# A fractional-Fourier block on one core: written-out turns, a packed inverse real transform, an earlier root and store

## The chip, the cores and the metric

One core of a Trainium2 chip runs the whole program in one launch. The metric is the device time of that launch in microseconds (us); lower is better. All data are float32.

## The reference

`x` has 8 images of 192 channels, 128x128 pixels. Two residual layers follow each other:

- Layer 0: `x + project_out(gelu(x1) * x2)`, where a 1x1 convolution to 510 channels, a 2x2-patch FFT weighting and a depthwise 3x3 convolution make x1 and x2.
- Layer 1: the normalised image goes through a 1x1 convolution to 48 channels, which split into three times 16. Cut to what matters here:

```python
x_0, x_05, x_1 = x1[:, :16], x1[:, 16:32], x1[:, 32:48]
Fre = frft2d(x_05, 0.5)                    # fractional transform: two complex 128x128 products
mag, pha = abs(Fre), angle(Fre)
mag_out = c1x1(c3x3(mag * mask1) * mask1 + c1x1(mag * mask2) * mask2); pha_out = c1x1(pha)
ifrft = abs(frft2d(mag_out * exp(1j * pha_out), -0.5))
fre = rfft2(x_1)                           # 128 x 65 complex
mo, po = c1x1(abs(fre)), c1x1(angle(fre))
x_1o = irfft2(mo * exp(1j * po), s=(128, 128))
x_0o = c1x1(x_0)
out = x + c1x1(concat([x_0o, ifrft, x_1o]))
```

## The kernel before

The program has stages one after the other: group statistics, layer 0, the norm's coefficients, `layer1_in` (the 1x1 convolution to 48 channels, which writes channels 16 to 47 to `x1_scratch` and 0 to 15, already convolved, to `cat_scratch`), `layer1_planes`, and `layer1_out`. The change lies in `layer1_planes` alone. It handles the transforms of all 8 images and, beside them, the output product of images 0 to 5 and of half of image 6; `layer1_out` does the rest.

**Work of one image in `layer1_planes`.**
- `forward`: 32 planes c (16 fractional, 16 real Fourier). Each is `first` (product into `ps_a`), a copy on ScalarE (ACT) into `tb` (L1401), `second` (product into `ps_b`), and a copy on VectorE (DVE) into `ri` (L1637). TensorE (PE) runs `first` of plane n+1 ahead of `second` of plane n; two buffers each.
- polar form: on ACT absolute values (L1408, L1409), arctangent (L1413), squares (L1417), root (L1423); on DVE the 18 steps of `polar`. The semaphore `pol_a` tells of the root.
- `store_polar`: four DMAs from SP's queue take magnitude and angle to DRAM (L1147, L1148); `load_mix` reads them back, regrouped by blocks of rows, into `gm` and `mp` (L1160 to L1164). Before it loads, it waits for the stores (L1152), for the mixing of the image before (L1156), and for the store of an earlier inverse's result (`cat_out`, L1158), because `po`, where the inverse collects its result, is the same memory as `gm`.
- `mixed`: 24 groups of products on PE (L1363), taken by ACT (L1484). Groups 16 to 19 are the 3x3 convolution (9 taps each, on `mp`); `select` on DVE puts them into the box (L1689), and groups 20 to 23 follow.
- `angle`: 12 steps on DVE, with cosine and sine on ACT, make `z = mag * (cos, sin)`; the last (L1601) tells `ang_v`. `regroup` on SP stores `z` and loads it back by planes.
- `inverse`: 32 planes again. Planes 0 to 15 are complex (128x128); `second`'s result is squared on ACT (L1465) and added on DVE (L1667) into `po`. Planes 16 to 31 are the inverse real transform: `z` holds 65 columns of real and imaginary part, `first` (L1341) makes a 65x256 result from two products of 256 columns, and `second` (L1347) multiplies its real and imaginary half, each with 65 rows, by `inv2` in two products of 128 columns; DVE copies the result into `po` (L1670). At the very end ACT takes the root of the first 16 planes in `po` (L1474) and tells `inv_a`, and `store_cat` on SP stores all 32 planes with one DMA (L1169).

**Blocks.** The output product of image m runs in 16 blocks of 8 rows, interleaved with the transforms: `block_first` (two products 48x128 by 512 columns on two row halves of PE, L1274), two additions on DVE (L1610), `block_second` (two products 48x64, L1284), one addition (L1616). GpSimd (POOL) loads and stores the blocks with its own DMAs (L1221 to L1231), three blocks ahead, over four buffers. The dictionaries ON_MIXED, ON_INVERSE, ON_FORWARD and ON_LAST say after which step each block comes: 0 and 1 in `mixed`, 2 to 9 in `inverse`, 10 to 15 in `forward`.

**Order.** Every engine walks through `turns` (L1087): the turns of the first images and of the last two are written out; the turn for i = 3, 4, 5, 6 is a hardware loop, `with eng.Fori(3, nb - 1) as i` (L1100), with this body:

```python
forward(i + 1, i * 64, i - 1, i - 3)        # with angle steps of image i-1, blocks 10..15 of image i-3
mixed(i, i + 1, i - 2)                      # with polar steps of image i+1, blocks 0, 1 of image i-2
inverse(i - 1, i * 64 + 32, i + 1, i - 2)   # with polar steps 9..17 of image i+1, blocks 2..9
```

SP's loop body (L1195) is load_mix(i), regroup(i-1), load_planes(i+2), store_polar(i+1), store_cat(i-1); POOL's loop is over images. A turn of this text is one pass of forward, mixed, inverse on PE.

## Time and profile before

| | us |
|---|---|
| median of 3 runs | 7905.91 (7903.74 to 7933.82) |
| the profiled execution's own time | 7880.46 |
| its span, first to last instruction | 7878.9 |
| PE busy | 6473.6 (82%) |
| DVE busy | 2755.7 (35%) |
| ACT busy | 2281.6 (29%) |
| POOL busy | 1623.5 (21%) |

`layer1_planes` takes the last quarter: its first transform starts 5944.4 us after the span's start and it ends at 7740.8. Times below count from the span's start. A PE record of a float32 product comes twice for each product of the program, so 4 records are two products.

### The profile page before, as it was taken

The page shows a single profiled execution, that of the slowest core. Times are in us where ns is not written, and L with a number is a line of the kernel's source. Part 1 is how long each engine was busy: PE and PEld are TensorE (multiplying, and loading weights), DVE is VectorE, ACT ScalarE, POOL GpSimd, SP SyncE. Part 2 cuts the span into 40 slices and gives each one's busy share as a digit, 9 for nine tenths or more (in the row PEclk, how much of TensorE's full clock was granted, in tenths as well). Part 3 has the DMA queues.
Part 4 walks back from the last instruction along what each step waited for, and adds up shares of the span by engine and source line. Part 5 has one row for each costly group of instructions (what it writes and reads, how often), then busy time and mean ns, then how long its engine had stood idle before and what let it go on. Part 6 is the DMA issues. An engine that isn't in the chain of part 4 may idle for free. (4 is left out here: it accounts for less than half of the span.)

```text
span 7878.9 us, 208536 instructions
## 1 busy us (share of the span) xinstructions
PE 6473.6 (82%) x86718; PEld 3399.7 (43%) x86718; DVE 2755.7 (35%) x4762; ACT 2281.6 (29%) x4814; POOL 1623.5 (21%) x2950
## 2 busy tenths in 40 slices
PE   0299999989989989999998998997674688877667
PEld 0044444445444444444444544543113455444333
DVE  7622222222222222222222222222004777666434
ACT  0133333333333323333333333332122333333210
POOL 0022222222222222222222222221000013333330
PEclk9999999999999999999999999998777899889778
DMA  8699989989989989998998998998993358777768
GB/s 351 215 227 228 231 200 226 232 200 232 230 208 228 229 204 233 227 228 199 230 233 203 235 231 214 235 238 191 286 285 74 85 144 233 222 213 211 215 195 272
DMA packets 1105773, 1727.92 MB, mean 219 GB/s; under 512 B 206334, under 2 KB 866607, under 8 KB 1082191
## 3 DMA queue, kind: packets, MB, share of 16 engines
q1 hardware_dynamic: 936846, 1210.91, 63.9%
q0 software_dynamic: 160320, 459.05, 21.4%
q10 hardware_dynamic: 7616, 44.05, 1.7%
q8 instruction: 709, 11.62, 0.7%
q14 instruction: 282, 2.30, 0.1%
HBM read 600.61 MB, written 293.86 MB: 114 GB/s over the span
## 5 line engine op out<-in xcount | busy, mean ns | idle before, releaser
L403 POOL DMA_DIRECT2D gp<-gq x2112 | 1138.4, 558 | 4298.3 <-DVE gq L678 3548.7
L471 PE MATMUL ps_cv<-pa,mats 32*32 32x260 f32 x67584 | 1674.9, 394 | 361.7 <-issue 176.1
L495 PE MATMUL ps_out<-gp,wout 128*128 128x256 f32 (+1 forms) x8448 | 1520.5, 389 | 10.3 <-issue 9.7
L678 DVE TENSOR_TENSOR gq<-ps_cv,gq 128x260 f32<-128x260 f32 (+1 forms) x2176 | 754.8, 409 | 2088.7 <-PE ps_cv L471 2067.6
L471 PEld LDWEIGHTS ps_cv<-pa,mats 32*32 32x32 f32 x67584 | 873.2, 104 | 1246.4 <-issue 1033.8
L495 PEld LDWEIGHTS ps_out<-gp,wout 128*128 128x128 f32 (+1 forms) x8448 | 1066.0, 165 | 467.3 <-issue 247.1
L446 PE MATMUL ps_in<-xs,wcur 128*128 128x512 f32 x2048 | 1101.0, 659 | 33.3 <-DVE bcur L720 24.6
L582 ACT ACTIVATE gq<-ps_cv 128x260 f32<-128x260 f32 (+1 forms) x2176 | 645.5, 384 | 1387.2 <-PE ps_cv L471 1383.3
L559 ACT ACTIVATE ha<-ps_in,bcur 128x512 f32<-128x512 f32 x1024 | 650.5, 688 | 1241.6 <-PE ps_in L449 1241.6
L692 DVE TENSOR_TENSOR xr<-ps_out,xr 128x512 f32<-128x512 f32 (+2 forms) x400 | 270.7, 677 | 1682.8 <-PE ps_out L495 1660.5
L449 PE MATMUL ps_in<-xs,wcur 64*128 64x512 f32 x2048 | 602.7, 663 | 0.5 <-issue 0.5
L446 PEld LDWEIGHTS ps_in<-xs,wcur 128*128 128x128 f32 x2048 | 357.1, 194 | 544.7 <-issue 455.1
L572 ACT COPY pa<-pa 128x520 f32<-128x520 f32 x512 | 300.2, 634 | 847.8 <-PE ps_cv L471 832.9
L850 PE MATMUL ps<-yin,w1cur 96*48 96x512 f32 x1024 | 309.6, 773 | 142.1 <-DMA yin<-y_scratch 142.1
L1401 ACT COPY tb<-ps_a 128x256 f32<-128x256 f32 (+1 forms) x512 | 187.2, 370 | 684.3 <-PE ps_a L1322 366.5
L1231 POOL DMA_DIRECT2D out<-by x312 | 194.7, 628 | 741.0 <-DVE by L1616 724.4
L449 PEld LDWEIGHTS ps_in<-xs,wcur 64*128 64x128 f32 x2048 | 155.6, 186 | 425.5 <-issue 425.4
L1221 POOL DMA_DIRECT2D by<-y_scratch x312 | 178.3, 573 | 558.4 <-DMA cat_scratch<-gm 452.3
L67 DVE BATCH_NORM_STATS2 st_stats<-st_x 128x6 f32<-128x512 f32 x384 | 231.0, 678 | 54.2 <-DMA st_x<-x 49.6
L1363 PE MATMUL ps_c<-gm,mix 128*128 128x512 f32 (+1 forms) x320 | 156.8, 628 | 111.1 <-DMA mp<-polar_scratch 63.7
L98 PE MATMUL norm_ps<-flat,fold 128*128 128x16 f32 x2 | 0.6, 368 | 301.1 <-PEq L50 301.1
L850 PEld LDWEIGHTS ps<-yin,w1cur 96*48 96x48 f32 x1024 | 81.1, 157 | 369.8 <-issue 369.8
(158 smaller groups left out, 4477.0 us busy)
## 6 DMA issues: line engine op xcount, KB each, us to landing
pa<-ha SPq DMA_DIRECT2D x2048, 130.0 KB
gp<-gq POOLq DMA_DIRECT2D x2048, 130.0 KB
pa<-ha SPq DMA_DIRECT2D x2048, 129.5 KB
st_x<-x SPq DMA_DIRECT2D x32, 3072.0 KB, 9.7
yin<-y_scratch SPq DMA_DIRECT2D x32, 3072.0 KB, 45.3
xs<-x SPq DMA_DIRECT2D x128, 512.0 KB
xr<-x SPq DMA_DIRECT2D x120, 512.0 KB
y_scratch<-xr SPq DMA_DIRECT2D x120, 512.0 KB, 6.8
```

The lines of the kernel that those rows point to most:

```text
L67: last = nc.vector.bn_stats(stats[:, (i * chunks + c) * 6:(i * chunks + c + 1) * 6], xin[p][:, c * 512:(c + 1) * 512])
L403: pool.dma_start(gp[q][:, 2 * c + n, pos, 0:w], gq[pos:P:4, c, 4 * n:4 * n + 4, 0:w]).then_inc(g_in[c], 16)
L446: nc.tensor.matmul(out[h], wcur[:, 0, k, :], v, start=True, stop=False, skip_group_check=True)
L449: mm = nc.tensor.matmul(out[h], wcur[Q * h:Q * h + Q, 1, k, :], v, start=False, stop=True, skip_group_check=True)
L471: mm = nc.tensor.matmul(ps_cv[i][B * j:B * j + B, 0:w], mats[B * i:B * i + B, dr, 8 * k + u, :], pa[B * i:B * i + B, k, u, dr * W:dr * W + w],
L495: mm = nc.tensor.matmul(out[at, lo * n:(lo + 1) * n].rearrange("p (r qy w) -> p r qy w", qy=1 if tail else 2, w=PC), wout[:, a, P:P + Q] i ...
L559: ins = nc.scalar.activation(dst, ps_in[h][:].rearrange("p (r f w) -> p r f w", f=4, w=PC), ACT.Identity, bias=bcur[:, k:k + 1])
L572: ins = nc.scalar.copy(pa[:, k, :, 0:W], pa[:, k, :, UNIT:SLOT])
L582: ins = nc.scalar.activation(gq[:, c, 4 * n + i, 0:w], ps_cv[i][:, 0:w], ACT.Gelu)
L678: ins = nc.vector.tensor_tensor(g, ps_cv[i][:, 0:w], g, ALU.mult)
L692: nc.vector.tensor_tensor(v, p, v, ALU.add).then_inc(added, 1)
L850: mm = nc.tensor.matmul(ps[c][at:at + C1, :], w1cur[:, h, :], yin[q][:, h, lo + c * 512:lo + (c + 1) * 512], start=(h == 0), stop=(h == 1) ...
```

## The change

1. The loop `Fori(3, nb - 1)` in `turns`, SP's loop and POOL's loop over images become Python loops: every turn is written out in the instruction stream.
2. The inverse real transform is packed. At its column 64, three small DVE operations (16 numbers in each of 128 partitions, through a new tile `swap`) put (-imag, real) in place of (real, imag) at the end of angle step 11. `first` then makes real parts of columns 0 to 63 in output rows 0 to 63 and imaginary parts of columns 1 to 64 in rows 64 to 127: four products of 128 columns, each 64 weight columns wide, in two column halves of PE. ACT copies 128x128 in place of 65x256. `second` is one product of 128 rows and 128 columns with a packed `inv2`.
3. The root of `po` moves from behind the inverse to behind its 28th copy (`c == 27`), just after the root of the polar form.
4. `store_cat` stores the first 16 planes once `inv_a` tells, the other 16 once `inv_v` tells: two DMAs and two waits in place of one. All waits on `cat_out` count 32 for each image in place of 16.
5. Blocks move: three in `mixed` (0 to 2; the first product of block 0 stands ahead of the wait for `gm`), seven in `inverse` (3 to 9), six in `forward`; the last inverse has its blocks after other steps, the last of them after step 30.

```diff
@@ -1020,7 +1020,8 @@
...
         inv1 = sb("inv1", [P, 2, 2 * SIDE])
-        inv2 = sb("inv2", [HALFW, 2, SIDE])
+        inv2 = sb("inv2", [P, SIDE])
+        swap = sb("swap", [P, 16])
         mix = sb("mix", [P, 13, P])
...
@@ -1078,10 +1079,9 @@
-        ON_MIXED = {0: 0, 2: 1}
-        ON_INVERSE = {1: 2, 5: 3, 9: 4, 13: 5, 17: 6, 21: 7, 25: 8, 29: 9}
-        ON_FORWARD = {3: 10, 8: 11, 13: 12, 18: 13, 23: 14, 28: 15}
-        ON_LAST = {n: k - 2 for n, k in ON_INVERSE.items()}
+        ON_INVERSE = {2: 3, 6: 4, 10: 5, 14: 6, 18: 7, 22: 8, 28: 9}
+        ON_FORWARD = {4: 10, 8: 11, 14: 12, 18: 13, 24: 14, 29: 15}
+        ON_LAST = {2: 0, 6: 1, 10: 2, 14: 3, 18: 4, 22: 5, 26: 6, 30: 7}
         LATER = 2
...
@@ -1097,7 +1097,7 @@
...
             inverse(1, 160, 3, 0)
-            with eng.Fori(3, nb - 1) as i:
+            for i in range(3, nb - 1):
                 forward(i + 1, i * 64, i - 1, i - 3)
...
@@ -1154,7 +1154,7 @@
...
                         sp.sem_inc(turn, 1)
-                        sp.wait_ge(cat_out, i * 16)
+                        sp.wait_ge(cat_out, i * 32 - 16)
                         sp.sem_inc(turn, 1)
...
@@ -1164,9 +1164,13 @@
...
                 def store_cat(i):
                     sp.wait_ge(inv_a, i + (1 + SEED))
                     sp.sem_inc(turn, 1)
-                    sp.dma_start(cat[i].rearrange(by_row)[:, 16:48], po).then_inc(cat_out, 16)
+                    sp.dma_start(cat[i].rearrange(by_row)[:, 16:32], po[:, 0:16, :]).then_inc(cat_out, 16)
+                    sp.wait_ge(inv_v, i + (1 + SEED))
+                    sp.sem_inc(turn, 1)
+                    sp.dma_start(cat[i].rearrange(by_row)[:, 32:48], po[:, 16:32, :]).then_inc(cat_out, 16)
...
@@ -1192,7 +1196,7 @@
...
-                with sp.Fori(1, nb - 2) as i:
+                for i in range(1, nb - 2):
...
@@ -1207,7 +1211,7 @@
...
                 store_cat(nb - 1)
-                sp.wait_ge(cat_out, nb * 16 + 16)
+                sp.wait_ge(cat_out, nb * 32 + 16)
...
@@ -1241,16 +1245,16 @@
...
-                            pool.wait_ge(cat_out, m * 16 + 48)
+                            pool.wait_ge(cat_out, m * 32 + 80)
...
-                pool.wait_ge(cat_out, 32)
+                pool.wait_ge(cat_out, 48)
...
-                with pool.Fori(1, nb - 2) as m:
+                for m in range(1, nb - 2):
...
@@ -1336,21 +1340,32 @@
...
                     def first(c, out):
-                        n, at, w = (SIDE, c * SIDE, ifrac) if c < 16 else (HALFW, FRAC + (c - 16) * HALFW, inv1)
+                        if c < 16:
+                            for k in range(2):
+                                mm = nc.tensor.matmul(out[:, 0:256], z[:, k, c * SIDE:(c + 1) * SIDE], ifrac[:, k, :], start=(k == 0), stop=(k == 1))
+                            return mm
+                        at = FRAC + (c - 16) * HALFW
                         for k in range(2):
-                            mm = nc.tensor.matmul(out[0:n, 0:256], z[:, k, at:at + n], w[:, k, :], start=(k == 0), stop=(k == 1))
+                            for h in range(2):
+                                mm = nc.tensor.matmul(out[HI * h:HI * h + HI, 0:SIDE], z[:, k, at + h:at + h + HI], inv1[:, k, h * SIDE:(h + 1) * SIDE], start=(k == 0), stop=(k == 1), skip_group_check=True)
                         return mm
                     def second(c, out):
-                        n, w, cols = (P, ifrac, 256) if c < 16 else (HALFW, inv2, SIDE)
-                        for k in range(2):
-                            mm = nc.tensor.matmul(out[:, 0:cols], tb[c % 2][0:n, k * SIDE:(k + 1) * SIDE], w[:, k, :], start=(k == 0), stop=(k == 1))
-                        return mm
+                        if c < 16:
+                            for k in range(2):
+                                mm = nc.tensor.matmul(out[:, 0:256], tb[c % 2][:, k * SIDE:(k + 1) * SIDE], ifrac[:, k, :], start=(k == 0), stop=(k == 1))
+                            return mm
+                        return nc.tensor.matmul(out[:, 0:SIDE], tb[c % 2][:, 0:SIDE], inv2[:], start=True, stop=True)
...
+                    if m is not None:
+                        block_first(m, 0)
                     pe.wait_ge(gm_in, i * 96 + (96 + 16))
...
@@ -1365,6 +1380,8 @@
...
                         group(j, [(11, gm[:, 1, j * 512:(j + 1) * 512])])
+                        if m is not None and j == 1:
+                            block_second(m, 0)
                     for j in range(4):
...
@@ -1372,13 +1389,16 @@
...
                     pe.wait_ge(mix_v, i * 5 + (1 + SEED))
+                    if m is not None:
+                        block_first(m, 1)
                     for j in range(4):
                         group(16 + j, [(tap, mp[:, 4 * j + tap // 3:4 * j + tap // 3 + 4, tap % 3:tap % 3 + BOX]) for tap in range(9)])
-                        if m is not None:
-                            if j in ON_MIXED:
-                                block_first(m, ON_MIXED[j])
-                            if j - 1 in ON_MIXED:
-                                block_second(m, ON_MIXED[j - 1])
+                        if m is not None and j == 0:
+                            block_second(m, 1)
+                        if m is not None and j == 1:
+                            block_first(m, 2)
+                        if m is not None and j == 2:
+                            block_second(m, 2)
                     for j in range(4):
...
@@ -1391,14 +1411,14 @@
...
-                def copy_between(base, rows, then):
+                def copy_between(base, columns, then):
...
                         act.wait_ge(pass2, base + (n - 1 + SEED))
-                        m = rows(n)
-                        nc.scalar.copy(tb[n % 2][0:m], ps_a[n % 2][0:m, 0:256]).then_inc(between, 1)
+                        w = columns(n)
+                        nc.scalar.copy(tb[n % 2][:, 0:w], ps_a[n % 2][:, 0:w]).then_inc(between, 1)
                         if n > 0:
...
@@ -1436,7 +1456,7 @@
...
-                    copy_between(base, lambda n: P, then)
+                    copy_between(base, lambda n: 2 * SIDE, then)
                     act.wait_ge(taken, base + (32 + SEED))
...
@@ -1468,11 +1488,11 @@
...
                                 root(early)
-
-                    copy_between(base, lambda n: P if n < 16 else HALFW, then)
-                    act.wait_ge(inv_v, i + (1 + SEED))
-                    nc.scalar.activation(po[:, 0:16, :], po[:, 0:16, :], ACT.Sqrt).then_inc(inv_a, 1)
-
+                        if c == 27:
+                            act.wait_ge(taken, base + (16 + SEED))
+                            nc.scalar.activation(po[:, 0:16, :], po[:, 0:16, :], ACT.Sqrt).then_inc(inv_a, 1)
+                    copy_between(base, lambda n: 2 * SIDE if n < 16 else SIDE, then)
                 def mixed(i, early, m):
...
@@ -1598,7 +1618,16 @@
...
                         dve.wait_ge(ang_a, i * 2 + (2 + SEED))
-                        v.tensor_tensor(w, a, mo[:, 0, :], ALU.mult).then_inc(ang_v, 1)
+                        mark(v.tensor_tensor(w, a, mo[:, 0, :], ALU.mult))
+                        linked()
+                        re, im = (z[:, k, FRAC + HALFW - 1:ALL:HALFW] for k in range(2))
+                        mark(v.tensor_copy(swap[:], re))
+                        linked()
+                        mark(v.tensor_scalar(re, im, -1.0, None, ALU.mult))
+                        linked()
+                        v.tensor_copy(im, swap[:]).then_inc(ang_v, 1)
...
@@ -1660,7 +1689,7 @@
...
-                    dve.wait_ge(cat_out, i * 16 + 16)
+                    dve.wait_ge(cat_out, i * 32 + 16)
...
@@ -1693,21 +1722,29 @@
...
+                    if m is not None:
+                        add_first(m, 0)
                     dve.wait_ge(gm_in, i * 96 + (96 + 16))
...
                     v.tensor_tensor(mp[:, 0:18:17, 1:BOX + 1], mp[:, 0:18:17, 1:BOX + 1], msk[:, 0:18:17].unsqueeze(2).broadcast_to([P, 2, BOX]), ALU.mult).then_inc(mix_v, 1)
+                    if m is not None:
+                        add_second(m, 0)
                     form(0, 1, 2, 3, 4)
+                    if m is not None:
+                        add_first(m, 1)
                     select(0)
-                    between_steps(0, m, {0: ON_MIXED[0]})
+                    if m is not None:
+                        add_second(m, 1)
                     form(5, 6)
                     select(1)
-                    between_steps(LATER, m, {0: ON_MIXED[0]})
+                    if m is not None:
+                        add_first(m, 2)
                     form(7, 8)
                     select(2)
-                    between_steps(0, m, {0: ON_MIXED[2]})
+                    if m is not None:
+                        add_second(m, 2)
                     select(3)
-                    between_steps(LATER, m, {0: ON_MIXED[2]})
...
@@ -1757,7 +1794,7 @@
...
-    inv2 = np.stack([twice * cos[:HALFW], -twice * sin[:HALFW]], 1) / N**2
+    inv2 = np.concatenate([twice[:N // 2] * cos[:N // 2], -twice[1:N // 2] * sin[1:N // 2], cos[N // 2:HALFW]]) / N**2
...
```

## Rows read from the trace of the kernel before

**Rows 1.** Windows, loop's turns: length; busy PE, PEld, DVE, ACT, POOL; clock, DMA share.

```profile
6532.40:6725.70 193.30, 169.71 (x690) 102.30 (x689) 141.57 (x149) 68.89 (x115) 74.68 (x128) 0.96 0.83 234
6725.70:6936.20 210.50, 172.47 (x688) 105.04 (x688) 141.33 (x150) 69.25 (x115) 73.07 (x128) 0.90 0.77 216
6936.20:7150.50 214.30, 171.68 (x688) 104.04 (x688) 141.19 (x149) 69.05 (x115) 74.32 (x128) 0.90 0.76 212
7150.50:7363.40 212.90, 172.99 (x689) 104.59 (x688) 141.31 (x150) 69.27 (x115) 73.65 (x128) 0.91 0.73 204
```

**Rows 2.** Timeline of PE where the turns of the loop begin: start, length, work, [idle before].

```profile
6529.49 1.03 PE L1341 MATMUL ps_a<-inv,z 128*65 128x256 f32 x4
6530.36 0.61 PE L1347 MATMUL ps_b<-inv,tb 65*128 65x128 f32 x4
6530.90 1.08 PE L1284 MATMUL ps_d<-bc,w2o 48*64 48x512 f32 x4
6531.90 0.71 PE L1347 MATMUL ps_b<-inv,tb 65*128 65x128 f32 x4
6532.45 1.03 PE L1322 MATMUL ps_a<-frac,xp 128*128 128x256 f32 x4
6535.26 1.81 PE L1328 MATMUL ps_b<-frac,tb 128*128 128x256 f32 x4 [1.78 <-ACT tb L1401]
...
6738.22 2.08 PE L1322 MATMUL ps_a<-frac,xp 128*128 128x256 f32 x4 [12.54 <-issue]
...
6951.71 2.08 PE L1322 MATMUL ps_a<-frac,xp 128*128 128x256 f32 x4 [15.55 <-issue]
```

**Rows 3.** Timeline of PE where `mixed` begins in four turns.

```profile
6412.16 2.08 PE L1363 MATMUL ps_c<-gm,mix 128*128 128x512 f32 x2 [9.90 <-DMA mp<-polar_scratch]
...
6605.77 2.07 PE L1363 MATMUL ps_c<-gm,mix 128*128 128x512 f32 x2 [5.25 <-DMA mp<-polar_scratch]
...
6817.24 3.78 PE L1363 MATMUL ps_c<-gm,mix 128*128 128x512 f32 x4 [7.57 <-ACT mo L1484]
...
7450.68 5.61 PE L1363 MATMUL ps_c<-gm,mix 128*128 128x512 f32 x9 [35.85 <-DMA mp<-polar_scratch]
```

**Rows 4.** Timeline of SP's queue: first polar store in three turns; store and load.

```profile
6348.40 0.37 SPq L1147 DMA_DIRECT2D polar_scratch<-t  x1
...
6528.90 0.37 SPq L1147 DMA_DIRECT2D polar_scratch<-t  x1
...
6546.21 3.53 SPq L1169 DMA_DIRECT2D cat_scratch<-gm  x1
6566.69 0.68 SPq L1160 DMA_DIRECT2D gm<-polar_scratch  x1
...
7359.53 0.36 SPq L1147 DMA_DIRECT2D polar_scratch<-t  x1
```

**Rows 5.** Timeline of ACT, end of an inverse in the loop.

```profile
7142.48 1.28 ACT L1423 ACT_TABLE_LOAD   x1
7143.78 2.78 ACT L1423 ACTIVATE t<-t 128x3088 f32<-128x3088 f32 x1
...
7150.95 1.91 ACT L1474 ACTIVATE gm<-gm 128x2048 f32<-128x2048 f32 x1 [2.11 <-DVEq L1679]
```

**Rows 6.** Groups of instructions: count, busy us, mean ns of one.

```profile
L446 PE MATMUL ps_in<-xs,wcur 128*128 128x512 f32 x2048 | 1101.0, 659 | 33.3 <-DVE bcur L720 24.6
...
L850 PE MATMUL ps<-yin,w1cur 96*48 96x512 f32 x1024 | 309.6, 773 | 142.1 <-DMA yin<-y_scratch 142.1
```

**Rows 7.** Groups between 5400 and 7879 us: a small DVE copy.

```profile
L892 DVE COPY b1cur<-b1all 112x1 f32 x8 | 1.1, 143 | 0.0
```

**Rows 8.** Timelines of PE and of SP's DMAs, the stage's end.

```profile
7727.00 0.71 PE L1347 MATMUL ps_b<-inv,tb 65*128 65x128 f32 x4
...
7730.13 0.38 SPq L1169 DMA_DIRECT2D cat_scratch<-gm  x1
7740.81 0.36 SPq L929 DMA_DIRECT2D w<-w2T  x1
```

## The prediction

> **What bounds the kernel now.** I read the page first, then windows over `layer1_planes`, then PE's timeline where one pass ends and the next begins, then SP's DMAs. The change touches only `layer1_planes`, so its gain has to come from that quarter of the span. The four loop turns [rows 1] do the same work: PE 170 to 173 us, DVE 141, ACT 69, DMA engines 73 to 83% busy. They don't take the same time: the first, i = 3, takes 193.3 us, the others 210.5, 214.3 and 212.9. What differs is how the turn begins [rows 2]. The first is entered by falling through: `forward` starts at 6532.45, directly behind the last product of `inverse`. The three others are entered by the jump back, and PE stands 12.5 and 15.6 us (the third is alike, 14.5) before the first product, with no release recorded ("issue"), and then runs slowly: the same two products take 2.08 us in place of 1.03.
>
> The second bound shows once that pause is absent [rows 3]: at 6605.77 `mixed` starts after a wait of 5.25 us for the DMA into `mp`, the last of `load_mix`. In a turn with the pause it doesn't wait for the load; ACT holds it instead (7.57 us). The load belongs to a chain that starts when the polar root of the previous pass ends [rows 4]: stores issued from 6528.9, the store of `po` at 6546.2, the load at 6566.7, `mixed` at 6605.8. From the first store, right behind the root, to `mixed` is 76.9 us, of which PE's `forward` fills some 67. In the pass ahead of the loop, with no block traffic yet, `mixed` starts at 6412.2 with the first polar store issued at 6348.4 (64 us); in the tail, with the regrouping in the queue, it is 7359.5 to 7450.7 (91 us). So PE bounds the turns with a jump, and the DMA chain bounds the one without.
>
> **1. Every turn written out.** Three jumps go. I price this by the turn that has none, not by the pause: 17.2 + 21.0 + 19.6 = 57.8 us [rows 1]. That is more than the three pauses (42.6), since the slow restart and ACT's wait in `mixed` go with them, and it already contains the 5.25 us wait for the load that comes in their place. The jumps of SP and POOL lie in waits: 0. The price of written-out code is bounded by the turns before i = 3 and after i = 6, which are written out already and show no such pause. The Trainium skill (Runtime: NRT & Kernel Launch, Instruction fetch mechanics) says that a taken branch out of the window breaks the sequential prefetch and costs a fetch; the rows agree in kind, it gives no time.
>
> **2. Packed inverse real transform.** A 256-column record takes 0.87/4 = 0.217 us (6529.49 to 6530.36 [rows 2]), so a 128-column one 0.108. A plane c >= 16 is now 4 x 0.217 + 4 x 0.108 = 1.30 us. New: `first` is 8 records of 128 columns in two column halves. Do the halves run side by side? L850 does it so: 0.302 us a record against 0.538 for the full-width L446, both 512 columns [rows 6]. The clock differs in the two stages, and not in L850's favour (granted 0.76 of full speed there), so I take a full factor of two: 4 x 0.108 = 0.43. `second` is 2 x 0.108 = 0.22. The price is the switch between half-width and full-width products, twice a plane. Around a block [rows 2], 6530.36 + 0.43 leaves 0.11 us to 6530.90, and 6530.90 + 0.86 leaves 0.14 to 6531.90: 0.25 for both. A plane becomes 0.90, saving 0.40. The bounds are 0.65 (switches free) and -0.25 (halves one after the other, switches paid). The Trainium skill (TensorEngine Tiling, Key Properties) says that a change of tiling mode drains TensorE. The trace's 0.25 us for both is such a drain at this size.
>
> Not all of it arrives. ACT runs two squares of 2.78 us and a root behind copies 20, 22 and 28. PE now fills that time today with planes of 1.30 and a block; shorter planes leave 0.3 and 0.9 us open. Up to the root 12 planes save 12 x 0.40 - 1.2 = 3.6 us (2.6 in the inverse without blocks, where the squares are uncovered).
>
> Three small DVE operations behind angle step 11: 0.143 us for the nearest [rows 7], with their links some 0.7 us. They sit before DVE's last copy of `forward`, so before ACT's absolute values. In a turn bound by the load that is mostly hidden; I charge 0.4 a turn.
>
> **3. Root of `po` at c = 27.** Today it runs 1.91 us behind the inverse [rows 5] and `forward`'s second product waits 1.78 [rows 2]. That goes. In its place ACT is busy 1.28 + 2.78 + 1.91 us at copy 28, and PE's wait there (about 1 us today) grows to about 3.2. Both lie behind the polar root and inside the load chain's time, `forward` having about 5 us of room: 0 in the loop.
>
> **4. Store in two DMAs.** On SP both halves queue behind the four polar stores, which take 17 us to issue, so `inv_a` and `inv_v` have long told and the added wait holds nobody; who would wait is `load_mix` and the regrouping behind it. One more DMA: +0.5 us, part of the chain below. At the end of the stage it counts, see 6.
>
> **5. Blocks.** A block costs PE about 2.3 us with its switches. One goes from `inverse` to `mixed`. Its first product stands ahead of the wait for `gm`, so it is free, and the second costs 1.1; with DVE's `select` a little later I put +1.3 in `mixed`, -2.3 ahead of the root.
>
> **The loop turn.** Root to `mixed` today 76.9, `mixed` to root 193.3 - 76.9 = 116.4. The second becomes 116.4 + 1.3 - 2.3 - 3.6 + 0.4 = 112.2. The first grows: the same bytes in less time raise the DMA share from 0.83 [rows 1] to about 0.86, and there is one more DMA; I take 78.3, nearest to the loop's own row, with 64 (no block traffic) and 91 (the tail) as bounds. Turn: 190.5, that is 2.8 less, four times: 11.2.
>
> **6. Head and tail.** The two inverses before the loop: 2.6, and 3.6 + 2.3 - 1.3 = 4.6: 7.2. Tail: `mixed` of image 7 +1.3; the inverse of image 6 has no squares: 16 x 0.40 + 2.3 - 0.5 = 8.2 less; the swap +0.7, on the path here; the last inverse 6.4 - 1.0 = 5.4 less. The end [rows 8]: the root ends at 7730.0, the store is issued at 7730.1, and the stage ends 10.6 us later. The root at the end (2.4 with its wait) goes, half the bytes remain; then the last block (POOL's stores, after step 30) ends last, some 8.3 us behind the last product (PE 1.1, DVE 0.7, then POOL's stores) against 7740.8 - 7727.7 = 13.1 now: 4.8 less. Tail: 16.4.
>
> **Sum.** 57.8 + 11.2 + 7.2 + 16.4 = 92.6 us. The profiled execution's own 7880.5 becomes 7788; the median of the runs shown is 25.4 us above that execution, so by it 7905.9 - 92.6 = **7813 us**.
>
> **The rivals.**
> - *The load chain gives the loop's gain back.* With the turns denser, stores, loads and POOL's blocks contend more, and root to `mixed` goes to the tail's 91 us. Four turns lose 4 x (91 - 78.3) = 51 us: 7864. For it: `mixed` waits for the load already at 193.3. Against: that turn had a DMA share of 0.83, and the new needs little more. Chance 0.14.
> - *Packing gives nothing.* If the halves of a 128-row product run one after the other, a plane costs 1.55: 0.65 more than forecast, on 12 planes in six inverses and 16 in two, some 68 us: 7881. For it: no row shows 128 rows by 64 columns in halves. Against: L850 with 96 rows. 0.07.
> - *The switch, slower than before.* 256 switches are added in the eight inverses. If each drained longer, because a full product with 128 rows must leave before a half starts, the gain is gone at 0.125 + 92.6/256 = 0.49 us each, and at 0.8 us the kernel takes 7813 + 256 x 0.675 = 7986. Against: the switches around blocks cost 0.11 and 0.14. 0.04. The Trainium skill's rule on the mode switch (TensorEngine Tiling, Key Properties) names no time and so leaves this open; the trace has only the short ones.
> - *The jump's pause returns.* The pause was fetching; written-out code needs as much fetched once, and a stall now and then would keep the turns at 205 us or more: 4 x 14.5 = 58 less gain, 7871. Against: no pause in the turns written out today. 0.06.
>
> **How the numbers follow.** The forecast has 0.69, and its own range is 7785 to 7840: switches free (-0.25 x about 110 = -27) below; +6 us a turn in the chain above. The range for 8 in 10 is 7780 to 7868: it takes in the load chain's rival; a chain at its lower bound of 64 us would need POOL's blocks gone, so it adds only the last 5 us below. 0.5% of this kernel is 39.5 us, about what a measurement can tell from no change: faster means under 7866. Faster: 0.69 + most of the chain's 0.14 = 0.80. Within 0.5% (the rest of it, packing, the returned pause): 0.14. Slower: 0.04 for the switch and 0.02 for a chain longer still: 0.06.
>
> **What would show it.** No "issue" gap over 1 us between L1347 and L1322; four turns of 188 to 194 us; `mixed` starting on a wait for `mp`, 76 to 80 us behind the polar root; L1341's `inv` records in pairs and a plane of 0.9 us between planes 24 and 27; ACT's two roots back to back behind one table load; a wait of about 3 us at plane 29; the stage's end some 8 us behind the last product. The prediction is wrong if the turns stay above 200 us, or if planes take 1.3 us or more.

## The result, and the profile after

The changed kernel takes 7828.66 us (median of 4 runs, 7828.41 to 7834.35), the kernel before 7904.82 (4 runs, 7901.52 to 7933.82): a ratio of 0.9898 with a 95% interval of 0.9875 to 0.992, which is 63 to 99 us less. (The medians alone give 0.9904, or 76 us.) The forecast of 7813 is 16 us too low, and the time lies inside its range. The profiled execution took 7828.87 us, its span is 7826.9. The one of before took 7880.46, 24 us under its median, so the two profiled executions differ by 52 us only.

The stage is compared by itself below, because the stages ahead of it, which no edit touches, vary: `layer1_planes` starts between 5926 and 5967 us in the fourteen profiles of this study, at 5944 before and at 5966 after. The stage takes 1722.1 us (5966.3 to 7688.4) against 1796.4: 74 us less, close to the 76 of the medians, while all other stages together took 22 us more (6104.8 against 6082.5). So the agreement of 74 with 76 is no closer than that scatter. Head 588.1 to 584.2, the four turns 831.0 to 782.7, tail 377.4 to 355.2 (cut at first products of `forward`). These are the turns, by the windows that answer to [rows 1], with the same columns:

```profile
6550.50:6745.40 194.90, 167.97 (x722) 99.42 (x721) 141.61 (x152) 67.36 (x115) 72.77 (x129) 0.92 0.84 233
6745.40:6950.10 204.70, 170.79 (x722) 101.22 (x721) 141.63 (x152) 67.27 (x115) 74.30 (x129) 0.90 0.80 222
6950.10:7136.40 186.30, 165.60 (x722) 98.41 (x721) 141.74 (x152) 67.27 (x115) 74.93 (x127) 0.94 0.86 241
7136.40:7333.20 196.80, 164.70 (x724) 96.57 (x723) 141.60 (x152) 68.23 (x116) 76.32 (x130) 0.92 0.77 222
```

They were to be alike, 188 to 194 us. They are 186 to 205, one of them over the 200 us that the prediction named as a sign of being wrong, and PE is busy less than before (669 us in the four in place of 687) while the spread is larger: something else than PE sets them.

PE's timeline answers to [rows 2]: three products of two packed planes, then the end of an inverse and the start of a turn.

```profile
6732.66 0.66 PE L1353 MATMUL ps_a<-inv,z 128*64 128x128 f32 x8
6733.25 0.49 PE L1361 MATMUL ps_b<-inv,tb 128*128 128x128 f32 x2
6733.67 0.66 PE L1353 MATMUL ps_a<-inv,z 128*64 128x128 f32 x8
...
6740.73 0.79 PE L1361 MATMUL ps_b<-inv,tb 128*128 128x128 f32 x2 [1.93 <-ACT tb L1421]
...
6744.41 1.23 PE L1361 MATMUL ps_b<-inv,tb 128*128 128x128 f32 x4
6745.43 1.91 PE L1326 MATMUL ps_a<-frac,xp 128*128 128x256 f32 x4
```

From one `first` to the next is 6733.67 - 6732.66 = 1.01 us: the halves do run side by side (8 records in 0.59 us with the switch, where one after the other would take 8 x 0.108 = 0.87, an estimate). `forward` follows the inverse with no gap, and so it does in all four turns. The wait of 1.93 us is that for ACT's roots at plane 29.

ACT's timeline, against [rows 5]: one table load, the polar root, the root of `po`.

```profile
6734.65 1.28 ACT L1443 ACT_TABLE_LOAD   x1
6735.95 2.78 ACT L1443 ACTIVATE t<-t 128x3088 f32<-128x3088 f32 x1
6738.63 1.89 ACT L1493 ACTIVATE gm<-gm 128x2048 f32<-128x2048 f32 x1
```

PE's timeline in the second turn, from the end of `forward` on, and then the same place of the fourth, against [rows 3]:

```profile
6793.17 2.08 PE L1278 MATMUL ps_d<-bc,w2o 48*128 48x512 f32 x4 [4.92 <-DMA bc<-cat_scratch]
...
6810.36 2.08 PE L1278 MATMUL ps_d<-bc,w2o 48*128 48x512 f32 x4 [7.25 <-DMA bc<-cat_scratch]
...
6816.89 0.71 PE L1332 MATMUL ps_b<-four,tb 128*128 128x130 f32 x4
6820.90 1.13 PE L1278 MATMUL ps_d<-bc,w2o 48*128 48x512 f32 x4 [3.29 <-issue]
6821.95 3.36 PE L1378 MATMUL ps_c<-gm,mix 128*128 128x512 f32 x4
...
6881.48 2.93 PE L1345 MATMUL ps_a<-ifrac,z 128*128 128x256 f32 x6 [7.04 <-DMA z<-back_scratch]
...
7206.15 2.08 PE L1278 MATMUL ps_d<-bc,w2o 48*128 48x512 f32 x4 [12.49 <-DMA bc<-cat_scratch]
7215.32 2.08 PE L1378 MATMUL ps_c<-gm,mix 128*128 128x512 f32 x2 [7.09 <-DMA mp<-polar_scratch]
```

So the load into `mp` is what `mixed` waits for in the fourth turn alone. In the other three PE waits for transfers earlier: for the input of blocks 14 and 15 (`bc`, 12.2 us together in the second turn), and in the second for `z` as well. In the fourth PE had waited 12.5 us for block 0's input just ahead of that, so there the block ahead of `mixed` and the load are both late. SP's queue in the second turn, against [rows 4]: first polar store, the two stores of `po`, the load.

```profile
6738.89 0.37 SPq L1147 DMA_DIRECT2D polar_scratch<-t  x1
...
6748.92 8.35 SPq L1170 DMA_DIRECT2D cat_scratch<-gm  x1
6757.39 4.69 SPq L1173 DMA_DIRECT2D cat_scratch<-gm  x1
6772.98 0.64 SPq L1160 DMA_DIRECT2D gm<-polar_scratch  x1
```

The load is issued 34.1 us behind the first store, against 37.8 in [rows 4], and `mixed` begins 83.4, 83.1, 77.0 and 83.5 us behind it in the four turns.

The stage's end, from PE's, SP's and POOL's timelines, against [rows 8]:

```profile
7674.00 1.07 PE L1288 MATMUL ps_d<-bc,w2o 48*64 48x512 f32 x4
...
7675.25 0.38 SPq L1173 DMA_DIRECT2D cat_scratch<-gm  x1
7688.40 0.36 SPq L929 DMA_DIRECT2D w<-w2T  x1
...
7676.41 1.65 POOL L1235 DMA_DIRECT2D out<-by  x3 [4.65 <-DVE by L1645]
```

The end comes 14.3 us behind the last transform's product (which ends at 7674.07), not 8.3, and 13.1 before.

### The profile page after: what moved, and what is told of

Read it like the earlier page. It is cut to its first block and busy times, and to the rows that moved or that the text cites. A ratio compares the mean times of both kernels' runs of the same rounds, so it can differ in the third digit from the quotient of the medians.

```text
span 7826.9 us, 206496 instructions
## 1 busy us (share of the span) xinstructions
PE 6437.9 (82%) x86974; PEld 3362.1 (43%) x86974; DVE 2758.6 (35%) x4786; ACT 2267.5 (29%) x4814; POOL 1626.5 (21%) x2950
## 5 line engine op out<-in xcount | busy, mean ns | idle before, releaser
L1332 PE MATMUL ps_b<-frac,tb 128*128 128x256 f32 x512 | 139.7, 397 | 110.8 <-ACT tb L1421 99.0
```

## The experiments

Twelve runs in three sets of four, each set on one chip with its own runs of the kernel before (medians 7891.88, 7896.29 and 7887.88 us). The changed kernel itself was run with the kernel before only, not in these sets, so variants are set against it by their ratios. The ratios are taken over all runs and differ from those of the medians by up to 0.002 (loops_kept: 0.9909, by medians 0.9890). "Stage" and "turns" are of the profiled execution: from the first transform to the end, and the sum of the four turns, taken from the end of one inverse to the end of the next (before_shifted's first turn thus holds the increments).

| kernel | time, us (range) | ratio to before (95%) | stage | turns |
|---|---|---|---|---|
| before | 7904.82 (7901.52-7933.82) | 1 | 1796.4 | 830.8 |
| after | 7828.66 (7828.41-7834.35) | 0.9898 (0.9875-0.992) | 1722.1 | 782.5 |
| only_unroll | 7833.53 (7812.57-7859.34) | 0.993 (0.9906-0.9954) | 1762.4 | 798.6 |
| loops_kept | 7804.79 (7780.06-7837.8) | 0.9909 (0.9882-0.9936) | 1710.9 | 777.9 |
| unpacked | 7837.53 (7822.36-7857.38) | 0.9934 (0.9912-0.9957) | 1751.7 | 800.5 |
| old_blocks | 7814.92 (7812.82-7851.52) | 0.9923 (0.9894-0.9952) | 1730.1 | 786.0 |
| early_root | 7777.96 (7772.17-7800.04) | 0.9851 (0.9808-0.9894) | 1701.8 | 761.3 |
| late_store | 7802.4 (7788.8-7807.78) | 0.9869 (0.9828-0.991) | 1713.8 | 769.4 |
| halves_apart | 7816.22 (7806.47-7835.27) | 0.9892 (0.9848-0.9937) | 1727.9 | 778.2 |
| before_shifted | 7890.87 (7870.08-7907.36) | 0.9985 (0.9963-1.0006) | 1800.4 | 833.9 |
| last_early | 7802.39 (7792.92-7811.34) | 0.9885 (0.9863-0.9906) | 1716.6 | 779.5 |
| block0_inside | 7803.07 (7793.03-7813.67) | 0.9882 (0.9861-0.9902) | 1731.7 | 788.8 |
| combined | 7814.03 (7786.55-7861.33) | 0.9908 (0.9871-0.9944) | 1737.5 | 800.4 |
| combined_loops | 7789.25 (7779.55-7816.13) | 0.9873 (0.9843-0.9902) | 1718.7 | 790.5 |

The intervals reach 16 to 35 us to either side, so variants of the changed kernel can hardly be told from each other by time. Their stage lengths are one execution each, in which the turns differ by up to 18 us among themselves; what is read below is which wait stands where. The profiled execution of loops_kept, 7780.06 us, was the fastest of its four, and the one of only_unroll, 7843.95, is 10 us over its median.

**only_unroll**: the kernel before with the three loops written out.

```diff
-            with eng.Fori(3, nb - 1) as i:
+            for i in range(3, nb - 1):
-                with sp.Fori(1, nb - 2) as i:
+                for i in range(1, nb - 2):
-                with pool.Fori(1, nb - 2) as m:
+                for m in range(1, nb - 2):
```

> The kernel before with its three loops (turns, SP, POOL) written out and nothing else. Theory of the prediction: the pause behind a jump goes and the turns 4 to 6 become like turn 3, 57.8 us less: 7904.8 - 58 = 7847. Rival: denser turns make the load chain or the block loads longer, and the gain is given back in part: 7865 to 7885. No 'issue' gap over 1 us at the start of forward in either.

The time fits the theory: 58 us less by the medians, 36 to 74 by the interval. The profile doesn't: the stage is 34 us shorter, and the turns go from 830.8 to 798.6, 32 us, where the first term of the sum had 57.8. They are 197 to 205 us long, not 193.3. PE's timeline, the start of `mixed` in three of them:

```profile
6603.72 2.07 PE L1363 MATMUL ps_c<-gm,mix 128*128 128x512 f32 x2 [16.13 <-DMA mp<-polar_scratch]
6801.66 2.07 PE L1363 MATMUL ps_c<-gm,mix 128*128 128x512 f32 x2 [17.04 <-DMA mp<-polar_scratch]
7007.73 2.07 PE L1363 MATMUL ps_c<-gm,mix 128*128 128x512 f32 x2 [25.15 <-DMA mp<-polar_scratch]
```

`forward` itself now takes 61 us, since it no longer waits for a block's input, and the time appears at `mixed`: 80.8, 81.5, 89.6 and 82.1 us behind the root, where 76.9 was taken from the one undisturbed turn of [rows 4].

**loops_kept**: the changed kernel with the three loops back (the diff above, reversed).

> The changed kernel with the three loops back (packing, root, stores and blocks stay). If the pauses alone are the main gain: three pauses of 12 to 16 us come back, less what waits absorb, so 7829 + 35 to 55 = 7864 to 7884, loop turns of 205 to 210. If the other parts carried the gain: within 15 us of 7829.

The theory of the pauses, 7864 to 7884, missed. Neither the time nor the stage is worse than the changed kernel's: with the other parts in, writing the turns out gives nothing that can be measured. By the two intervals it could still be worth up to some 36 us here (an estimate), but not 57.8. PE's timeline where its three jumps end (only the second has a gap ahead of it):

```profile
6702.38 1.62 PE L1326 MATMUL ps_a<-frac,xp 128*128 128x256 f32 x4
...
6897.15 2.07 PE L1326 MATMUL ps_a<-frac,xp 128*128 128x256 f32 x4 [5.92 <-issue]
...
7085.88 1.12 PE L1326 MATMUL ps_a<-frac,xp 128*128 128x256 f32 x4
```

The pause is 0, 5.9 and 0 us where it was 12.5, 15.6 and 14.5. The count of instruction packets in the DMA view of each turn is 6, none, 9 and 1 here, and 6, 9, 9 and 9 in the kernel before: the pause and the packets come and go together, with the same jump.

**before_shifted**: the kernel before with 128 semaphore increments in PE's stream ahead of its loop, so that the loop's code stands elsewhere in memory.

```diff
+            for _ in range(pad):
+                eng.sem_inc(o_pe, 1)
             with eng.Fori(3, nb - 1) as i:
```

> The kernel before (loops kept) with 128 more semaphore instructions on PE ahead of the loop, which only shift the loop's body in the instruction stream. If the pause behind a jump is the same for every jump: stage 1796 and three pauses of 12 to 16 us. If it depends on where the body lies against the 16 KB blocks in which code is fetched (the changed kernel with its loops had pauses of 0, 6 and 0 and fetched nothing in one turn): fewer fetches or shorter pauses, stage 1796 - 20 to 40; or longer ones.

All three pauses at the jump are gone (a gap of 18.6 us stands once where the increments run), and the kernel is not faster: 0.9985. The three turns behind a jump are 19 us shorter together, and the increments cost as much once. The windows of the three turns behind a jump, from `forward` to `forward`:

```profile
6772.40:6978.10 205.70, 172.84 (x690) 104.02 (x689) 141.39 (x149) 69.07 (x115) 73.81 (x128) 0.93 0.79 220
6978.10:7185.60 207.50, 173.81 (x690) 104.77 (x689) 141.43 (x149) 69.29 (x115) 74.03 (x128) 0.92 0.79 218
7185.60:7391.00 205.40, 172.12 (x690) 103.75 (x688) 141.26 (x149) 69.14 (x115) 73.49 (x128) 0.93 0.75 211
```

PE's timeline in the first of them: the turn's first product, its second, and `mixed`.

```profile
6772.36 1.03 PE L1324 MATMUL ps_a<-frac,xp 128*128 128x256 f32 x4
6777.26 1.34 PE L1330 MATMUL ps_b<-frac,tb 128*128 128x256 f32 x4 [3.88 <-ACT tb L1403]
...
6859.61 2.93 PE L1365 MATMUL ps_c<-gm,mix 128*128 128x512 f32 x3 [7.57 <-ACT mo L1486]
```

A turn without PE's pause is 205 to 208 us, only 5 to 8 less than the 210 to 214 of [rows 1]. ACT still jumps (3.9 us late), two block inputs are 6.1 and 4.7 us late in `forward`, and `mixed` stands 7.57 us behind ACT. So of the 12 to 16 us of a pause, about half had hidden waits that now show.

**unpacked**: the changed kernel with the inverse real transform, ACT's copy and angle step 11 as before.

```diff
-                        for k in range(2):
-                            for h in range(2):
-                                mm = nc.tensor.matmul(out[HI * h:HI * h + HI, 0:SIDE], ...)
+                        for k in range(2):
+                            mm = nc.tensor.matmul(out[0:n, 0:256], z[:, k, at:at + n], w[:, k, :], ...)
```

> The changed kernel with the inverse real transform as it was (two 256-column products, two of 65 rows, a 65x256 copy, no swap). By the prediction's terms packing is worth 3.6 us in each loop turn and 2.6 + 3.6 + 5.9 + 5.4 outside, 32 us: 7861. Rival: the turns are bound by block loads in forward, packing buys nothing inside them, and 10 to 15 us at most outside: 7839 to 7844.

The stage is 29.6 us longer, the inverses of the turns 71.9, 71.8, 72.3 and 68.9 us against 65.9, 65.9, 68.8 and 63.9: packing is worth about what it was priced at (32 us in the expectation). The time, 0.9934 against 0.9898, agrees. By groups of instructions between 6200 and 7700 us, `first` and `second` unpacked (the first two rows, in that kernel) and packed:

```profile
L1345 PE MATMUL ps_a<-inv,z 128*65 128x256 f32 x512 | 137.5, 392 | 0.0
L1351 PE MATMUL ps_b<-inv,tb 65*128 65x128 f32 x512 | 82.8, 287 | 18.4 <-ACT tb L1412 16.9 <-DVE gm L1681 1.3
```

```profile
L1353 PE MATMUL ps_a<-inv,z 128*64 128x128 f32 x1024 | 89.0, 297 | 0.0
L1361 PE MATMUL ps_b<-inv,tb 128*128 128x128 f32 x256 | 65.7, 346 | 22.8 <-ACT tb L1421 12.9 <-DVE gm L1699 8.2 <-DVE gm L1696 1.1
```

PE is busy 65.6 us less with them, over 128 planes, and waits 4.4 us more for ACT and DVE.

**halves_apart**: `first` with its two loops exchanged, so that the two halves of one k no longer follow each other.

```diff
-                        for k in range(2):
-                            for h in range(2):
+                        for h in range(2):
+                            for k in range(2):
```

> The changed kernel with the two column halves of the packed inverse's first product in the other order: both products of one half, then both of the other. If the halves ran side by side only because neighbouring products lie in different halves, a plane goes from 1.00 to 1.43 us, 104 to 128 planes, stage 1722 + 40 to 50. If TensorE overlaps them in any order: stage within 5 us of 1722.

The inverses are 66.0, 66.0, 66.0 and 68.2 us: the order doesn't matter (in the last of them PE waited 4.6 us for `z`).

**old_blocks**: the changed kernel with the block steps of before (two in `mixed`, eight in `inverse`).

```diff
-        ON_INVERSE = {2: 3, 6: 4, 10: 5, 14: 6, 18: 7, 22: 8, 28: 9}
+        ON_MIXED = {0: 0, 2: 1}
+        ON_INVERSE = {1: 2, 5: 3, 9: 4, 13: 5, 17: 6, 21: 7, 25: 8, 29: 9}
```

> The changed kernel with the blocks at the steps of before (two in mixed, eight in inverse). By the prediction's terms the move is worth 1.0 us a turn: 7829 + 6 = 7835. Rival, from the trace after: in the turns 3 to 5 the first product of block 0 stands ahead of mixed, waits there 3.3 us for DVE and runs 1.1 us, so without it mixed begins 4 us sooner behind forward: 7829 - 3 x 4 + 6 = 7823 or less.

The inverses are 69.8 to 70.9 us again, `mixed` comes 75.7 to 80.0 us behind the root in place of 77 to 83.5, and the turns are together about as long (786.0 against 782.5). The stage is 8 us longer, where the theory had 6 and the rival at least 6 less; one profile can't tell such a difference. Part 5 moves a block's time and, as far as these runs show, little else.

**late_store**: parts 3 and 4 undone, the root of `po` behind the inverse and one store.

```diff
-                        if c == 27:
-                            act.wait_ge(taken, base + (16 + SEED))
-                            nc.scalar.activation(po[:, 0:16, :], po[:, 0:16, :], ACT.Sqrt).then_inc(inv_a, 1)
+                    act.wait_ge(inv_v, i + (1 + SEED))
+                    nc.scalar.activation(po[:, 0:16, :], po[:, 0:16, :], ACT.Sqrt).then_inc(inv_a, 1)
```

> The changed kernel with the root of po behind the inverse and one store of 32 planes, as before. Prediction's terms: 0 in the loop, some 2 us in the head, and at the end 2.4 us of root and half a store more, less what the last block costs there: stage 1722 + 2 to 6. If the root behind the inverse holds forward again (1.8 us a turn, and forward is on the path in three turns): 1722 + 8 to 12.

Both expectations had a longer stage; it is 8 us shorter. The time is not over the changed kernel's either (0.9869 against 0.9898), and the end is 14.4 us behind the last product, as there. Parts 3 and 4 as they stand give nothing that can be measured.

**early_root**: the root of `po` at `c == 17`, and its 16 planes stored ahead of the polar stores.

```diff
-                        if c == 27:
+                        if c == 17:
...
+                    store_root(i - 1)
                     store_polar(i + 1)
                     store_cat(i - 1)
```

> The changed kernel with the root of po behind copy 18 in place of 28 (c == 17), and the store of its 16 planes ahead of the polar stores on SP; the other 16 stay behind them. If the chain root to mixed (83 us in three of four turns) is made longer by the stores of po in it, 1 MB leaves it: chain 77 to 79, stage 4 to 7 us a turn shorter, some 25 us in all (stage 1722 to about 1697), 7803 by the median. Rival: the block loads in forward bind, the chain has slack, and the same bytes only move: stage within 6 us of 1722.

The fastest run here: 7777.96 us, ratio 0.9851. `mixed` comes 83.2, 69.2, 79.7 and 76.2 us behind the root, on average 4.7 less than in the changed kernel, and the stage is 20 us shorter, as the theory had it (25), not the rival (within 6). That it beats the kernel before is sure. That it beats the changed one isn't: the intervals overlap (0.9894 against 0.9875), and so does the one of late_store, run in the same set with the root at its old place (0.9869, 0.9828 to 0.991). PE's timeline in its third turn: what a shorter chain leaves.

```profile
6962.56 2.08 PE L1283 MATMUL ps_d<-bc,w2o 48*128 48x512 f32 x4 [10.51 <-DMA bc<-cat_scratch]
6968.77 2.07 PE L1383 MATMUL ps_c<-gm,mix 128*128 128x512 f32 x2 [4.14 <-DMA mp<-polar_scratch]
```

**last_early**: the blocks of the last inverse after earlier steps.

```diff
-        ON_LAST = {2: 0, 6: 1, 10: 2, 14: 3, 18: 4, 22: 5, 26: 6, 30: 7}
+        ON_LAST = {1: 0, 4: 1, 8: 2, 12: 3, 15: 4, 18: 5, 21: 6, 24: 7}
```

> The changed kernel with one dictionary altered: the blocks of the last inverse come after steps 1, 4, 8, 12, 15, 18, 21 and 24 in place of 2 to 30. Theory: behind the last product the stage waits for GpSimd, whose store of the last block is issued 3 us behind it, lands some 7 us later and is followed by a drain of 3.4 us (stage's end 14.3 us behind the last product). With that block six steps earlier the second store of po, landed 9.6 us behind the last product, ends last: the end comes 10 to 11 us behind it, and the stage is some 4 us shorter, too little to show in the median. Rival: the half store and the barrier set the end by themselves: it stays at 13 to 14.5 us. The prediction on record had 8.3.

Timelines of POOL, PE and SP at the stage's end:

```profile
7649.88 1.65 POOL L1235 DMA_DIRECT2D out<-by  x3 [3.43 <-DVE by L1645]
...
7654.89 1.23 PE L1361 MATMUL ps_b<-inv,tb 128*128 128x128 f32 x4
...
7656.60 0.38 SPq L1173 DMA_DIRECT2D cat_scratch<-gm  x1
7662.98 0.36 SPq L929 DMA_DIRECT2D w<-w2T  x1
```

The last block's store is now issued 6 us ahead of the end of the last transform's product instead of 2.3 behind it, and the end comes 6.9 us behind that product: more than was expected. It was POOL's block that set the end. The store of `po` lands sooner too, 6.4 us from issue to the end at the most.

**block0_inside**: block 0's first product behind the first four groups of `mixed`, its second behind groups 4 to 7 (DVE's additions likewise).

```diff
-                    if m is not None:
-                        block_first(m, 0)
                     pe.wait_ge(gm_in, i * 96 + (96 + 16))
...
+                    if m is not None:
+                        block_first(m, 0)
                     for j in range(4):
                         group(4 + j, ...)
+                    if m is not None:
+                        block_second(m, 0)
```

> The changed kernel with the first product of block 0 moved from ahead of the wait for gm to behind the first four groups of mixed, its second product behind groups 4 to 7. In the changed kernel mixed starts 4.4 us behind forward in three turns of the loop, of which 3.3 are a wait of block 0's first product for VectorE's addition of block 15. Theory: that wait holds mixed while the load has landed, so mixed now starts 0 to 1 us behind forward in the turns whose load is not late; a block inside mixed costs 1.1 more there; net 2 to 3 us a turn less, 8 to 12 in the stage, at the edge of what three rounds tell. Rival: the load lands so late that mixed waits for mp in place of the block, 3 to 4 us, and the turns stay as long or grow by 1 us each.

**combined**: early_root, block0_inside and last_early together; no other edit.

> The changed kernel with three edits together: root of po behind copy 17 and its store ahead of the polar stores (early_root), block 0 inside mixed (block0_inside), the last inverse's blocks earlier (last_early). Each edit worth what its own profile gives: the stage at 1685 to 1695 us, against 1702 with the early root alone and 1722 in the changed kernel, and the time 7755 to 7775. Rival: what is taken from one wait goes to the next, the block loads of GpSimd or the load of z: the stage at 1700 or more, time as with the early root alone, 7778, or above.

Neither edit gave what its theory had. block0_inside: the stage is 10 us longer, not 8 to 12 shorter; in two of its four turns `mixed` starts right behind `forward`, in the other two it waits 3.3 and 4.9 us for `mp`, as its rival had it. combined: it took 7814.03 us, not 7755 to 7775; the stage at 1737.5 is over the 1700 of its rival, but the reason is not one that either theory named. `mixed` does start without the 4.4 us in all four turns, and is longer for it: 64 us, and 58 to 64 in block0_inside, against 52.5. The timelines of combined say why; DVE at the end of `forward`, then ACT, then PE:

```profile
6807.96 3.37 DVE L1626 TENSOR_TENSOR z<-mo 128x3088 f32<-128x3088 f32 x1
6811.36 0.17 DVE L1631 COPY swap<-z 128x16 f32<-128x16 f32 x1
...
6812.47 0.28 DVE L1671 COPY ri<-ps_b 128x130 f32<-128x130 f32 x1
...
6812.79 2.78 ACT L1433 ACTIVATE t<-ri 128x3088 f32<-128x3088 f32 x1 [5.11 <-DVE ri L1671]
6815.47 2.76 ACT L1434 ACTIVATE t<-ri 128x3088 f32<-128x3088 f32 x1
...
6818.86 3.38 PE L1381 MATMUL ps_c<-gm,mix 128*128 128x512 f32 x4 [7.78 <-ACT mo L1509]
```

The last product of `forward` ends at 6809.36, but DVE copies it at 6812.47 only, behind angle step 11 with its three small operations and the addition of block 15. ACT takes its absolute values of 2.78 and 2.76 us after that copy, and only then a group of `mixed`; PE has two buffers, so it gets no further than two groups until 6818.86, 9.5 us behind the end of `forward`. In the changed kernel that point is at 6827.1, 9.5 us behind 6817.6 too: the 4.4 us ahead of `mixed` lie inside it. Block 0 was free there. Inside, it costs its own 2.1 us, 3.0 for which its neighbour's second product waits for DVE, and slower products behind the two waits (18 records take 7.83 us, elsewhere 5.71): from that point to the end of `mixed` it is 54.4 us against 47.3.

**combined_loops**: combined with the three loops kept as hardware loops; no other edit.

> The kernel combined, with the three loops kept as hardware loops. Theory from the runs so far: once the other parts are in, the pause at the jump is mostly absent (0, 5.9 and 0.1 us in the loops_kept run, where it was 12.5 to 15.6 before), and what is left of it fills waits for the load: time within 15 us of combined. The prediction on record, by which written-out turns are worth 57.8 us, gives 7815 to 7835; the 34 us that the unrolling alone was worth in the kernel before give 7790 to 7810.

7789.25 us against 7814.03 for combined (0.9873 against 0.9908, intervals overlapping). That is 25 us less, where the theory had 15 either way, and the prediction's 57.8 us more is out: by the two intervals writing the turns out is worth at most some 10 us here (an estimate). Again it shows no gain beside the other parts. PE's gaps at the three jumps are 0.1, 6.8 and none, by the same timeline as in loops_kept.

## Why the prediction was right, and where its split was not

The sum, 92.6 us, is 18 more than the stage's 74.3 and 16 more than the medians' 76; the interval of the ratio, 63 to 99 us, holds all three. So the time bears the total out, and only the profiles speak on the split. Part of the hit is luck: the other stages alone differ by 38 us among the profiles (6067.6 to 6105.4), more than the 28 us from the forecast to an end of its range, and the whole gain was had with the loops in place too (step 1). By its own steps:

1. **Every turn written out, 57.8 us: too large by the profiles, and no term of its own beside the other parts.** It priced the turn "by the turn that has none", 193.3 us. Alone the edit gives 32 us in the turns (only_unroll), since such turns take 197 to 205 when they follow each other: the wait for `mp` grows from the 5.25 us of [rows 3] to 16 to 25. The time of only_unroll, 58 us less by the medians, would bear the term out, so what the edit is worth alone isn't settled. The turn of 193.3 followed turns with less block traffic, and its load may have found a quieter queue; that last link is argued, not shown. On top of the other parts the edit shows no gain (loops_kept, combined_loops): there most pauses were gone with the loops in place. And before_shifted shows that the largest thing [rows 2] has, the pause at PE, was worth 5 to 8 us of its 12.5 to 15.6. The Trainium skill (Runtime: NRT & Kernel Launch, Instruction fetch mechanics) says that a taken branch whose target isn't in the window of fetched code forces a fetch before execution goes on. The pauses of [rows 2] agree with that in kind; at five of six jumps of loops_kept and before_shifted no pause and at most one instruction packet follows, over a body as long, and the measurement decides. What makes a jump free there is open: the same loop body and the same jump did both.
2. **Packing: right.** A plane is 1.01 us, not 0.90: `first` takes 0.59 with its switch (0.555 forecast), `second` 0.42 (0.345). Up to the root that is 12 x 0.29 = 3.5 us less than 1.30, and the inverses with their block moved lost 71.1 - 65.9 = 5.2 (3.6 + 2.3 forecast). unpacked gives back 29.6 us of the stage. The rivals "packing gives nothing" and "the switch" are out: a plane with both switches is shorter than before.
3. **Root of `po`: right that it is worth nothing in the loop.** "About 3.2" at plane 29 was 1.36 + 1.93 us, both behind the root; nothing of the time.
4. **Store in two: right that it costs nothing** in the loop; late_store shows no loss either way.
5. **Blocks: right**, "so it is free" too, though for another reason than it gave: ACT, not the load, holds `mixed` meanwhile. `mixed` from the end of `forward` is 4.4 + 52.5 = 56.9 us against 57.2 to 58.2 in the turns of before that didn't wait for the load.
6. **The loop turn, 190.5: 5 us short.** `mixed` to root was to be 112.2: it is 111.5, 111.3 and 111.1, and 121.6 in the turn that waited 7.0 for `z`. Root to `mixed` was to be 78.3 and is 81.7 on average. Four times 3.4 is 14 us, and four times the 1.7 by which the mean of `mixed` to root (113.9) is over 112.2 is 7: together the 20.7 us between 762 and 782.7. The first rival ("the load chain gives the loop's gain back") is half true: root to `mixed` grew, to 83 in three turns and not 91, and most of it shows as waits for block inputs inside `forward`.
7. **Head 7.2, measured 3.9. Tail 16.4, measured 22.2**, of two errors. The end was to be 8.3 us behind the last product; it is 14.3, because the term gave POOL's last block 6.5 us (8.3 - 1.1 - 0.7) for its store and the end, and they take 12 (7676.4 to 7688.4). last_early mends it: 6.9. late_store, with root and store as before, ends 14.4 us behind the product too: at the end these two parts gave nothing. Against that, root to `mixed` in the tail fell from 91 to 80.5 us, which no term had. Written-out turns alone don't bring it (only_unroll 90.5), and no run without one of the parts loses it: loops_kept 81.5, unpacked 78.9, late_store 80.0, old_blocks 84.0. Its cause is open; the block steps are a third of it by these single profiles.

What sets the turns now isn't shown. By the DMA view a turn moves 43.7 to 45.4 MB (43.5 to 45.5 before), so a shorter turn has a higher DMA share by arithmetic: 0.86 at 186.3 us and, in early_root, 0.85 and 251 GB/s at 181.0. PE is idle 21 to 34 us in each, in waits that change place from turn to turn.

## What to carry to other kernels

Before a pause is priced, ask which waits it hides. The best turn of a trace is a bound, not a price: four turns without a pause took 197 to 205 us where the best had 193. Where several engines and queues share a turn with little slack each, price the sum of waits between two fixed points (here root to `mixed`), because single waits move. At a stage's end, follow every engine that still has a store to issue, not only the one that was last before.

## What the runs showed of the hardware

- A loop's jump on PE costs between nothing and 15.6 us, both with the same body (before_shifted and before; within loops_kept 0 and 5.9); 128 small instructions ahead of the loop turned 12.5, 15.6 and 14.5 us into 0, 0 and 0. The instruction packets on the DMA queue tell which it was: 9 in each loop turn entered with a pause, none or one where the jump was free.
- Column halves with 128 rows of float32 run side by side: 297 ns a record of 128 columns where the full-width one of 256 takes 392, the order of the halves making no difference (66.0 us an inverse either way). Going to halves and back costs about 0.16 us in `first` and 0.20 in `second` of each plane (0.59 and 0.42 measured, less 0.43 and 0.22, an estimate for the products alone from 0.217 us a record of 256 columns [rows 2]).
